# A two-layer cross-attention, FFN and experts kernel: f32 experts' inner layer, masks added by TensorE, maxima turned by TensorE, LayerNorm's end on VectorE

### What is the reference?

```python
# x, ctx: (64, 128, 256) f32; 16 heads of 16; ln = LayerNorm without weights
x = x + attn0(ln(x), ctx, mask)          # biases on q, k, v, o; masked scores -> -1e9
x = x + ffn0(ln(x))                      # relu(h @ Wq1.T + b1) @ Wq2.T + b2, Wq = ternary of W; F = 1024
x = x + attn1(ln(x), ctx, valid_len)     # no biases; keys at or past the length -> -1e6
y = ln(x)
base  = y @ W_base + b_base
h     = relu(y @ Wd1[e] + bd1[e])        # 8 experts, inner width 64
recon = h @ Wd2[e] + bd2[e]
idx   = argmin_e mean((recon - y) ** 2)  # one expert for each batch entry
x = x + base + relu(y @ Wa_down[idx] + ba_down[idx]) @ Wa_up[idx] + ba_up[idx]
```

### Which lines change?

- The mask of layer 0: TensorE writes -1e30 times a 0/1 matrix (`hide_q`, `hide_k`) into the bank of a quad, and the scores are added to it; VectorE's combined add and maximum become a plain reduction as in layer 1, and GpSimd's product with `keep` after the exponential goes.
- The maxima's transposes: a matmul with an f16 identity into banks `M0`, `M1`, a copy by ScalarE and one transfer, in place of VectorE's transpose and four transfers.
- LayerNorm's end (`normalise`): VectorE, as (x - mean) * rstd; the `shifts` steps go, and rows without any key get a huge variance instead of a factor of zero.
- The experts' inner layer: `hd` and `Wd2` stay f32, two experts on the two halves of the partitions; the f16 splits (`split_high`, `split_low`, the copies in `hd_relus`, `hd_lows`) go.
- The bias of v is folded into that of o once, by a matmul (`fold`); ScalarE copies both layers' v.
- Weights, biases, masks and x are laid out so that each is one transfer with a contiguous run for each partition; keys 1 have a wait of their own.
- All five order tables are new; the first lines of two are shown.

```diff
 SP_ORDER = """
-weights 0; load_mask 0; load_x 0; load_ctx 0; store_zeros; weights 2; load_mask 1; weights 1; load_x 1; weights 3
-load_ctx 1; spill 0 1 0; load_x 2; spill 0 0 0; stack 0 1 0; stack 0 0 0; store_lengths; spill 0 1 1; spill 0 0 1
...
+weights 0; load_mask 0; load_ctx 0; weights 1; load_ctx 1; weights 7; weights 3; load_x 0; weights 8; load_mask 1
+spill 0 1 0; load_x 1; weights 5; weights 6; spill 0 0 0; weights 9; stack 0 1 0; stack 0 0 0; weights 2; load_ctx 2
...
 PE_ORDER = """
-count 0; keys 0 0; values 0 0; turn 0 0; queries 0 0; count 1; keys 0 1; turn 0 1; queries 0 1; values 0 1
-scores 0 0 0; scores 0 0 1; scores 0 0 2; scores 0 0 3; scores 0 0 4; scores 0 0 5; scores 0 0 6; scores 0 0 7
...
+count 0; keys 0 0; keys 0 1; turn 0 0; count 1; queries 0 0; turn 0 1; queries 0 1; fold; keys 1 0; scores 0 0 0
+scores 0 0 1; scores 0 0 2; scores 0 0 3; values 0 0; scores 0 0 4; keys 0 2; scores 0 0 5; scores 0 0 6
...
+        WEIGHTS = (
+            ("k0", wk[0][:], halves(wk0)),
...
+            ("experts", wd1s[:].rearrange("p k e r -> p (k e r)"), wd1),
+            ("experts", wd2s[:].rearrange("p m d -> p (m d)"), wd2),
...
             def load_mask(p):
                 mask_q.done(sp, p - 1)
-                sp.dma_start(mq_ld[:], mqv[:, PB * p:PB * p + PB, :]).then_inc(mask_loaded[p % 2], 16)
                 mask_k.done(sp, p - 1)
-                sp.dma_start(mt_ld[:], mtv[:, PB * p:PB * p + PB, :]).then_inc(mask_loaded[p % 2], 16)
+                sp.dma_start(m_ld[:].rearrange("p n b t -> p (n b t)"), masks[p]).then_inc(mask_loaded, 16)
...
-            def apply_mask(p, j):
...
+            def copy_max(l, p, b):
+                m_turned[l].done(act, p, b)
+                if p:
+                    act.wait_ge(m_landed[l][b], 16 * p)
+                nc.scalar.activation(mrows[:, l, b], bank[f"M{b}"][0:2 * H, 0:P], ACT.Copy).then_inc(m_rows[l].sem, 1)
...
             def hd_relus(p, j):
                 hd_ready.done(act, p, j)
-                act.wait_ge(weights_passed, 6)
-                if j:
-                    hd_low.done(act, p, 1)
-                else:
-                    hd_low.done(act, p - 1)
+                loaded["columns"].done(act, 0)
                 rec_ready.done(act, p - 1, 2 * j + 1)
                 for m in range(2):
-                    nc.scalar.activation(hd[:, m], bank[f"hd{j}"][:, m * T:m * T + T], ACT.Relu, scale=H_DOWN,
-                                         bias=bd1s[:, 2 * j + m:2 * j + m + 1]).then_inc(hd_relu.sem, 1)
-                for m in range(2):
-                    hd_relu.done(act, p, 4 * j + m)
-                    for s in range(2):
-                        half = slice(R * s, R * s + R)
-                        ins = nc.scalar.activation(hs[half, 2 * (2 * j + m) + s], hd[half, m], ACT.Copy)
-                    ins.then_inc(hd_relu.sem, 1)
+                    n = 2 * j + m
+                    nc.scalar.activation(hd[:, n], bank[f"hd{j}"][:, m * T:m * T + T], ACT.Relu,
+                                         bias=column("bd1")[:, n:n + 1]).then_inc(hd_relu.sem, 1)
...
+            def normalise(s, p, b):
                 pow_done[s].done(dve, p)
...
+                T_ready[s].done(dve, p - 1)
+                nc.vector.tensor_scalar(xn[:, s, b], xr[:, p, b], mv[:, s, b, 0:1], rstd[:, s, b:b + 1], ALU.subtract,
+                                        ALU.mult).then_inc(normed[s].sem, 1)
...
             def maximum(l, p, j):
                 b, half, s = j // 4, j % 4 // 2, j % 2
...
-                bias_ready.done(dve, p, b)
-                for a in range(4):
-                    h = half * UH + s + 2 * a
-                    ins = nc.vector.tensor_tensor_reduce(
-                        out=S[:, a * P:a * P + P], in0=S[:, a * P:a * P + P],
-                        in1=bias0[:, p % 2, b], scale=1.0, scalar=-3e38,
-                        op0=ALU.add, op1=ALU.max, accum_out=mx[:, l, b, h:h + 1])
-                ins.then_inc(max_done[l].sem, 1)
+                nc.vector.reduce_max(mx[:, l, b, half * UH + s:half * UH + s + UH - 1:2],
+                                     SB[j % 2][:].rearrange("p (a t) -> p a t", a=4), AX.X).then_inc(max_done[l].sem, 1)
...
-            def hd_lows(p, m):
...
+            def hide(dst, hidden):
+                nc.tensor.matmul(dst[:], neg_ident[:], hidden.unsqueeze(1).to_broadcast([P, 4, P]), start=True, stop=False,
+                                 skip_group_check=True)
...
             def scores(l, p, j):
                 b, half, s, r = j // 4, j % 4 // 2, j % 2, ring(l, p)
                 S = claim(f"S{j % 2}", max_done[l], p, j)
+                if l == 0:
+                    q_hidden.done(pe, p)
+                    hide(S, hide_q[:, p % 2, b])
...
                     ins = nc.tensor.matmul(S[:, a * P:a * P + P], qs[0:MASK_ROW + 1, r, h, t0:t0 + P],
-                                           ks[0:MASK_ROW + 1, r, h, t0:t0 + P], start=True, stop=True)
+                                           ks[0:MASK_ROW + 1, r, h, t0:t0 + P], start=(l == 1), stop=(l == 1 or a == 3),
+                                           skip_group_check=True)
                 ins.then_inc(s_ready[l].sem, 1)
...
+            def turn_max(l, p, b):
+                dst = claim(f"M{b}", m_rows[l], p, b)
+                m_low[l].done(pe, p, b)
+                nc.tensor.matmul(dst[0:2 * H, 0:P], m16[:, l, b].rearrange("p n h -> p (n h)"), ident16[:], start=True, stop=True).then_inc(m_turned[l].sem, 1)
...
             def reconstruct(p, m):
                 dst = [claim(f"rec{2 * m + s}", diffed, p, 2 * m + s) for s in range(2)]
-                hd_low.done(pe, p, m)
-                pe.wait_ge(quant, 9)
+                hd_relu.done(pe, p, m)
+                loaded["experts"].done(pe, 0)
                 for k in range(KD):
-                    for n, part in enumerate((wd2h, wd2l)):
-                        for s in range(2):
-                            ins = nc.tensor.matmul(dst[s][:, k * T:k * T + T], part[:, 2 * m + s, k * P:k * P + P],
-                                                   hs[:, 2 * m + s], start=(n == 0), stop=(n == 1))
+                    for s in range(2):
+                        half = slice(R * s, R * s + R)
+                        ins = nc.tensor.matmul(dst[s][:, k * T:k * T + T], wd2s[half, m, k * P:k * P + P], hd[half, m],
+                                               start=True, stop=True)
                 ins.then_inc(rec_ready.sem, 1)
```

More of the change, by code:

```diff
@@ L111 @@
[L111 to L120, removed]
@@ new lines @@
+squares 1 0; exps 1 3 0; exps 1 3 1; exps 1 3 2; exps 1 3 3; squares 1 1; exps 1 3 4; squares 1 2; squares 1 3
+a_relus 0; exps 1 3 5; exps 1 3 6; exps 1 3 7; copy_xT 3 2; squares 1 4; squares 1 5; squares 1 6; squares 1 7
+hd_relus 2 0; squares 2 0; hd_relus 2 1; squares 2 1; squares 2 2; a_relus 1; squares 2 3; squares 2 4; squares 2 5
+copy_xT 3 3; squares 2 6; squares 2 7; hd_relus 3 0; squares 3 0; hd_relus 3 1; squares 3 1; squares 3 2; squares 3 3
+squares 3 4; squares 3 5; squares 3 6; a_relus 2; squares 3 7; a_relus 3
@@ new lines @@
+add_ffn 3; statistics 2 3; epsilons 2 3; turn_out 1 1 0; normalise 2 3 0; normalise 2 3 1; maximum 1 2 0
+maximum 1 2 1; invert 1 1 0; maximum 1 2 2; maximum 1 2 3; turn_back 1 1 0; turn_out 1 1 1; max_high 1 2 0
+invert 1 1 1; max_low 1 2 0; maximum 1 2 4; turn_back 1 1 1; maximum 1 2 5; add_att 1 1; statistics 3 1
+maximum 1 2 6; epsilons 3 1; low 1 0 3; maximum 1 2 7; max_high 1 2 1; normalise 3 1 0; normalise 3 1 1
+max_low 1 2 1; differences 0 0; differences 0 1; differences 0 2; differences 0 3; turn_out 1 2 0; differences 0 4
@@ new lines @@
+scores_t 0 0 1; scores 0 1 4; scores 0 1 5; scores_t 0 0 2; scores_t 0 0 3; keys 0 3; mix 0 0 0; turn 0 2
+scores 0 1 6; turn_max 0 0 1; turn_max 0 1 0; queries 0 2; scores_t 0 0 4; scores_t 0 0 5; scores 0 1 7
+scores_t 0 0 6; scores_t 0 0 7; count 2; turn_max 0 1 1; mix 0 0 1; scores_t 0 1 0; values 1 0; scores_t 0 1 1
+scores_t 0 1 2; output 0 0; scores_t 0 1 3; scores_t 0 1 4; values 0 2; scores_t 0 1 5; scores_t 0 1 6; turn 0 3
+mix 0 1 0; queries 0 3; scores 0 2 0; scores_t 0 1 7; count 3; scores 0 2 1; turn 1 0; mix 0 1 1; scores 0 2 2
@@ new lines @@
+scores 1 2 3; mix 1 1 1; scores 1 2 4; hidden 0 0; scores 1 2 5; turn_max 1 2 0; turn 2 3; output 1 1; scores 1 2 6
+queries 1 3; scores_t 1 2 0; scores_t 1 2 1; scores 1 2 7; hidden 0 1; reconstruct 0 0; turn_max 1 2 1
+scores_t 1 2 2; scores_t 1 2 3; reconstruct 0 1; mix 1 2 0; reconstruct 0 2; reconstruct 0 3; scores_t 1 2 4
+turn 3 1; scores_t 1 2 5; scores 1 3 0; scores 1 3 1; values 1 3; scores 1 3 2; scores 1 3 3; hidden 1 0
+scores 1 3 4; scores_t 1 2 6; scores 1 3 5; scores_t 1 2 7; scores 1 3 6; losses 0; scores 1 3 7; mix 1 2 1
@@ new lines @@
+reconstruct 1 0; turn_max 1 3 0; turn_max 1 3 1; hidden 1 1; reconstruct 1 1; scores_t 1 3 0; scores_t 1 3 1
```

(141 more changed lines are left out.)

513 lines of the change are left out of this document (209 added, 304 removed), and 7 rows, old and new, of the table _ARGS.

### What did one profiled run look like?

The page is one execution under the profiler, slowest core; times in us unless marked ns, Lnnn a source line. Parts: engine busy times, 40 slices in busy tenths (PEclk is TensorE's granted clock), DMA queues, the critical chain, the costliest instruction groups (busy, mean ns, idle before and its releaser), DMA issues.

```text
span 268.3 us, 5607 instructions; the slowest of 8 cores (262.1 to 268.3 us)
## 1 busy us (share of the span) xinstructions
PE 209.9 (78%) x1884; PEld 168.6 (63%) x1884; DVE 211.3 (79%) x704; ACT 160.6 (60%) x385; POOL 151.3 (56%) x153
## 2 busy tenths in 40 slices
PE   0583842989869897869979999899898898775952
PEld 0462721868758686658758788788677676553631
DVE  3445696889999999997795777789999997968721
ACT  8127450450668746784661595577887997697711
POOL 4860234766868877876933453234555666675520
PEclk9996775579979999999958999999999999999777
DMA  5798769781656337706403332463000211112021
GB/s 122 191 265 270 191 136 218 82 260 46 165 127 161 98 85 105 156 4 189 88 1 118 81 84 81 121 158 82 1 3 1 65 42 31 29 39 61 1 81 56
DMA packets 34702, 27.45 MB, mean 102 GB/s; under 512 B 10225, under 2 KB 31474, under 8 KB 34674
## 3 DMA queue, kind: packets, MB, share of 16 engines
q1 hardware_dynamic: 34162, 25.52, 39.4%
q0 software_dynamic: 512, 1.58, 2.1%
HBM read 19.62 MB, written 7.34 MB: 101 GB/s over the span
## 4 chain that ended last, share of the span: by engine, by line
DVE 34%; PE 31%; issue 10%; DMA 9%; ACT 9%; POOL 4%; SPq 2%; POOLq 0%; ACTq 0%; DVEq 0%
DVE psum L1019 6%; DMA ctxT<-in_ctx 5%; DVE hs L1114 5%; PE psum L1234 4%; PE psum L1222 4%; PE psum L1287 4%; ACT dif L870 3%; PE psum L1260 3%; PE psum L1299 3%; DVE shift L943 3%; POOL pT L672 3%; DVE dif L1122 3%; PE psum L1273 2%; PE psum L1335 2%; DVE mx L1019 2%
## 5 line engine op out<-in xcount | busy, mean ns | idle before, releaser
L803 ACT ACTIVATE pT<-psum 128x512 f32<-128x512 f32 x64 | 35.9, 595 | 36.5 <-PE psum L1273 36.3
L672 POOL TENSOR_TENSOR pT<-pT,keep 128x512 f32<-128x512 f32 x32 | 43.5, 1380 | 12.7 <-ACT pT L803 11.7
L703 POOL TENSOR_TENSOR dif<-xT,bd2s 128x512 f32<-128x512 f32 x32 | 34.0, 1081 | 8.9 <-ACT dif L870 7.2
L1260 PE MATMUL psum<-ks,qs 65*128 65x128 f16 x256 | 26.4, 241 | 13.9 <-DVE mx L1019 6.4
L1019 DVE CUSTOM_DVE_ANT_0 psum<-psum,bias 128x128 f32<-128x128 f32 x128 | 32.4, 320 | 2.7 <-PE psum L1260 2.7
L1260 PEld LDWEIGHTS psum<-ks,qs 65*128 65x128 f16 x256 | 19.0, 107 | 20.4 <-DVE mx L1019 9.6
L731 ACT ACTIVATE xn<-xr,shift,rstd 128x256 f32<-128x256 f32 x32 | 17.8, 594 | 19.9 <-DVE shift L943 19.7
L870 ACT ACTIVATE dif<-dif 128x256 f32<-128x256 f32 x64 | 25.8, 406 | 5.5 <-DVE dif L1122 5.2
L657 POOL TENSOR_TENSOR rstd<-veps,mhalf 128x2 f32<-128x2 f32 x16 | 11.3, 709 | 30.8 <-DVE veps L928 23.4
L1273 PE MATMUL psum<-qs,ks 67*128 67x128 f16 x256 | 23.2, 225 | 5.3 <-DMA qs<-mrows 2.1
L1222 PE MATMUL psum<-ctxT,wk 128*128 128x256 f32 x64 | 20.5, 477 | 6.0 <-DMA ctxT<-in_ctx 6.0
(11 more groups left out here) (113 smaller groups left out, 512.2 us busy)
## 6 DMA issues: line engine op xcount, KB each, us to landing
scr<-packed SPq DMA_DIRECT2D x24, 256.0 KB, 2.7
ks<-scr SPq DMA_DIRECT2D x16, 256.0 KB, 4.0
qs<-scr SPq DMA_DIRECT2D x8, 512.0 KB, 4.9
xr<-in_x SPq DMA_DIRECT2D x4, 256.0 KB, 6.4
ctxT<-in_ctx SPq DMA_DIRECT2D x4, 256.0 KB, 5.4
dif<-in_w1t SPq DMA_DIRECT2D x1, 1024.0 KB, 9.3
hhl<-in_w2t SPq DMA_DIRECT2D x1, 1024.0 KB, 13.1
qs<-mrows SPq DMA_DIRECT2D x64, 2.0 KB
```

The costliest lines, as they stand in the source:

```text
L672: nc.gpsimd.tensor_tensor(blk, blk, keep[:, p % 2, j // 4].unsqueeze(1).to_broadcast([P, 4, P]), ALU.mult).then_inc(masked.sem, 1)
L703: nc.gpsimd.tensor_tensor(dif[:, e % 4], xT3[:, p % 2], bd2s[:, e].unsqueeze(2).to_broadcast([P, KD, T]), ALU.subtract).then_inc(targeted. ...
L803: nc.scalar.activation(pT[:, j], XB[j % 2][:], ACT.Exp, scale=SCALE).then_inc(exp_done[l].sem, 1)
L1260: ins = nc.tensor.matmul(S[:, a * P:a * P + P], qs[0:MASK_ROW + 1, r, h, t0:t0 + P], ks[0:MASK_ROW + 1, r, h, t0:t0 + P], start=True, stop ...
```

### How long did it take before?

| what | value |
|---|---|
| three runs | 268.3, 272.81, 271.26 us; median 271.26 us |
| the profiled execution | 268.3 us, which is also its span; cores 262.1 to 268.3 us |
| busy over the span | TensorE 209.9 us (78%), VectorE 211.3 (79%), ScalarE 160.6 (60%), GpSimd 151.3 (56%) |
| 0 to 47 us | TensorE busy 22.2 us, VectorE 26.7 us |
| 47 to 235 us | TensorE busy 167.1 us of 188, VectorE 166.7 us |
| 235 to 268 us | TensorE busy 20.8 us of 33, VectorE 18.0, ScalarE 18.3 |
| HBM traffic | 19.62 MB read, 7.34 MB written; 34,702 packets |
| TensorE's waits on VectorE, 80 to 235 us | 9.8 us in six groups, the longest wait 2.3 us |

### What happened to the run time?

The kernel now needs 4.7% less time.

The changed kernel takes 257.7 us (median of four runs, 256.01 to 259.51) against 270.52 us for the kernel before, measured beside it: a ratio of 0.9528, 95% interval 0.9434 to 0.9623, so about 12.8 us less. The profiled execution is the one of 258.04 us; the spans of its cores are 252.9 to 256.2 us.

What follows compares the result with a forecast made beforehand. The prediction took the middle to be bound by TensorE, start and end by waits; 8 + 6 + 3 + 5 = 22 us off 268.3 to 271.3 gave about 248 us, range 237 to 259.

Steps and rivals of the forecast that it cites:

- the start: Start of the kernel: first projection about 8 us earlier, plus 6 us counted from cheaper layer-0 maxima on VectorE.
- the middle: Middle, bound by TensorE: its sum grows about 8 us, about 10 us of its waits on VectorE go; 3 us gained.
- The 13.20 us context piece: Start: context transfer in the chain behind many small transfers; asking earlier, with one transfer per weight, gains about 8 us.
- The 6 us of cheaper maxima: Start: layer-0 maxima at 1.56 us per quad against 0.66 plain; 14 us less on VectorE, 6 counted.
- The mis-sized term: Middle: about 10 us of TensorE's waits on VectorE go, against about 8 us of added TensorE work.
- The way to 277 us: Rival: mask matmuls lengthen the middle 0.4 us each, f32 saves nothing, orders queue; chance of over 2% slower 0.02.
- The price of the f32 reconstruction: Middle, TensorE: f32 inner layer as 64 matmuls of 0.25 us, 16 us, replacing 2 x 12.9 us; 10 us back.
- The mask matmuls: Middle, TensorE: 64 added matmuls of 512 columns, estimated 0.25 to 0.4 us each, 16 to 25 us.
- End: End: last pairs' hidden rows skip a copy and a subtraction, 0.67 us per VectorE half; 5 us gained.

### Why was the prediction right, and where its steps were not?

The forecast of 248 us, in a range of 237 to 259, held the measured 257.7 us near its upper edge: the direction was right, but 22 us were forecast where 12.8 came. That the sum lands in the range is partly luck: the start (up to the first transposed score matmul), counted as 14 us gained, lost 6, and the middle (from there to the last one), counted as 3, gave 12.6.

**The main cause.** The experts' inner layer in f32 made most of the gain. Alone, in the old orders and with the mask work left as it was, it took 258.54 us, ratio 0.9561; the mask matmuls alone took 264.0 us, ratio 0.9809; both together 254.96 us, ratio 0.9408. The whole change is at 0.9528; the intervals of the last two overlap (0.933 to 0.9486 and 0.9434 to 0.9623). So these two parts give all of the gain, and none shows from the rest of the change (new orders, maxima turned by TensorE, LayerNorm's end on VectorE, the folded bias, the new layouts), whose pieces were not tried one by one. By medians over the cores the experts' part took 5.5 us off the end (51.4 to 45.9), 3.0 us off the stretch where attention and experts overlap (39.3 to 36.3) and 3.2 us off the stretch before it. The first two have their mechanism in the traces: 21.4 us of VectorE's subtractions and 13.2 us of ScalarE's copies were in the way of the reconstruction, and where attention and experts overlap VectorE was busy for 37.73 of 39.30 us. From 178 us to 262 us the subtractions alone were 15.6% of the kernel's chain of waits. The 3.2 us ahead of the experts stay open: VectorE was busy 9.1 us less there (113.71 to 104.62), of which the one-time splitting of Wd2, 2.2 us on VectorE beside 1.9 on ScalarE, is only a part.

**Start: forecast 14 us gained, 6 us lost.** This is the step that failed. It was said that one transfer for each weight and the context asked for earlier bring the first projection forward by 8 us, and that cheaper maxima save 6 more. The first keys did start sooner, but by 2.4 us (7.6 us against 10.0), and the first scores came at 38.9 us against 33.7. The 13.20 us context piece in the old chain is the second pair's: it ends at 24.64 us, and the first projection stood at 10.0. In the old order TensorE takes the second pair's projections first and reaches the first scores behind them without a pause; but these scores also need the first pair's queries, spilled to DRAM and read back, and that path ended at nearly the same time (with the mask part alone TensorE waited 0.18 us there for the read-back). Bringing the context forward could not gain more than the slower of the two.

The 6 us of cheaper maxima did not come either, for two reasons. Their price was too high: 1.56 us for a quad of the old kind adds up durations of instructions that overlap. In the trace of the kernel before the eight quads of the first pair took 8.5 us on VectorE, 1.07 each, and with the mask part alone they took 6.0, so a pair saves 2.5 us and not 7. And the start did not hang on them alone. From the first scores to the first transposed ones it took 13.8 us by the medians over the cores in the kernel before, 14.1 with the mask part alone and 14.1 after. With the mask part alone VectorE was done with the first pair's maxima at 40.2 us, and TensorE then waited 8.1 us for the read-back of the second pair's queries, whose scores stand ahead in its order. Once VectorE's work was shorter, a transfer ended last.

In the new order ScalarE writes constant rows for 7.29 us (12.03 to 19.3) between the first keys and the copy of x's transpose, and the first queries then ran at the lower of TensorE's two clock levels (granted 0.50, which is 1.2 GHz) after it had idled 2.30 us:

```profile
17.70:19.80 2.10, 2.04 (x9) 1.53 (x9) 1.16 (x5) 0.00 (x1) 0.73 (x1) 1.00 0.92 258
```

in the kernel before, and after

```profile
20.00:23.80 3.80, 3.78 (x8) 2.52 (x8) 0.88 (x2) 0.81 (x2) 0.69 (x2) 0.50 1.00 330
```

With the constant rows moved ahead of the first keys, into idle time, the first scores came at 35.7 us and the kernel took 254.99 us. The first transposed scores still come at 50.2 us (median of the cores) against 46.5 in the kernel before, and 3.2 of these 3.7 us are there at the first scores (35.9 against 32.7). That run's chain of waits names two pieces: the write of the first queries to DRAM, and behind the first scores a stop of VectorE for GpSimd's `gam`, with six of the pair's eight maxima behind it:

```profile
22.87 6.50 DMA scr<-packed
...
41.21 0.15 DVE L843 TENSOR_SCALAR gam<-gam 128x1 f32<-128x1 f32 x1 [3.22 <-POOL gam L678]
```

What each of them costs was not tried.

**Middle: forecast 3 us gained, 12.6 came.** TensorE's sum was to grow by about 8 us. Over the whole span it grew by 7.5, but not where it was forecast: by 0.6 in the middle (152.25 to 152.85), by 9.0 in the start (22.25 to 31.21, with 131 instructions in place of 94 and some of them at half clock), and it fell by 2.1 at the end. The mis-sized term is what TensorE's waits are worth. They were counted as 10 us against 8 us of work. In fact its idle time in the middle fell by 13.2 us, and the clock rose from 0.94 to 1.00. That pays for up to 0.06 x 170.7 = 10 us of work, an estimate from the two rows of the profiles, and was not counted at all. In the kernel before, a wait on VectorE cost twice. TensorE around one of them (stretch, its length, TensorE's busy time, ..., granted clock third from the end):

```profile
131.00:133.50 2.50, 2.47 (x48) 1.76 (x44) 1.52 (x4) 1.64 (x4) 2.50 (x4) 1.00 0.00 0
133.50:135.90 2.40, 0.07 (x4) 0.04 (x2) 2.37 (x4) 0.65 (x2) 1.70 (x2) 0.89 0.00 0
135.90:142.00 6.10, 6.10 (x26) 4.85 (x27) 4.48 (x12) 3.74 (x8) 2.27 (x2) 0.50 0.01 1
```

It idled for 2.3 us and then worked for 6 us at half clock, at 100% busy. The way to 277 us, on which each mask matmul lengthens the middle, did not come: with the mask part alone the stretch from the first to the last transposed scores took 160.7 us by the medians over the cores, in place of 168.3. Of its terms only queueing in the new orders shows, and that in the start.

**The price of the f32 reconstruction: right by two errors.** It was put at 16 us from 64 instructions of 0.25 us. The kernel after has 128 such instructions, since every f32 matmul appears as two, which would have been 32 us at the price of the hidden layer's. It took 17.1 us, because the two experts of a pair stand on the two halves of the rows and their matmuls overlap (below).

**The mask matmuls** were put at 0.25 to 0.4 us; the groups list 13.2 + 12.2 us for 64, 0.40 us each, in times that overlap their successors', and they stand about 0.22 us apart in the chain of waits when TensorE runs without a break. The first is the upper end of the range, the second lies just under its lower end.

**End: forecast 5 us, measured 5.5** (50.5 to 45.0), for the reason given: hidden rows without a copy and a subtraction. The experts' part alone took as much off (51.4 to 45.9 by the medians).

Against the two parts in the old orders, the rest of the change, new orders included, makes the stretch before the experts 2.7 us shorter by the medians over the cores (119.2 against 121.9) and the overlapping one 1.1 us longer, but loses 5.4 us in the start. Put the other way, old work under the new orders took 299.9 us (mask work back on VectorE and GpSimd) and 289.59 us (experts' inner layer back in f16 parts), against about 270 us for all of the old work in the old orders: an order fitted to one set of durations can't be judged with another.

### What carries over to other kernels?

Price a part by adding it alone to the old order as well as by taking it out of the new one: here the second gave 30 and 20 us above the kernel before, and only the first told which part made the gain. Count a wait of a nearly full TensorE with the half-clock stretch that follows it, and not as idle time alone. In a start that runs through a chain of transfers, look up what each engine does between the first result and the copy that the next step needs; 7.29 us of constants written there held up that copy by 1.9 us and the first scores by about 3 us (38.8 against 35.9 by the medians); written while the first load was under way they delayed nothing, and the first keys still started at 7.6 us.

### What did the runs show of the hardware?

f32 matmuls of 64 rows, alternating between the upper and the lower half of the rows and between two PSUM banks, took 17.1 us for 128 instructions, 0.13 us each, against 15.5 us for 64 instructions of 128 rows with the same 256 columns, 0.24 us each. A single one lasts as long either way (median 376 and 379 ns), so it is the overlap that differs. Eight of either kind in the kernel after:

```profile
232.87 1.99 PE L1269 MATMUL psum<-xT,wd1s 128*128 128x256 f32 x8
...
237.32 1.13 PE L1281 MATMUL psum<-hd,wd2s 64*128 64x256 f32 x8 [0.53 <-DVE dif L1028]
```

The Trainium skill, TensorE: Matmul & The Clock Gate, Part 3 (Packing small matmuls), says that matmuls on different row groups of the array run at the same time. The 1.13 us in place of 1.99 agree.

Some very short VectorE instructions were stretched while GpSimd worked. In the kernel before, two operations on 128x2 elements took over 1 us each, beside two GpSimd subtractions, and the second ended with them at 135.2 us (VectorE and GpSimd in one stretch of the timeline):

```profile
132.93 2.27 POOL L709 TENSOR_TENSOR hhl<-work,hhl 128x512 f16<-128x512 f32 x2
133.00 1.10 DVE L941 TENSOR_TENSOR rstd<-rstd,lenpos 128x2 f32<-128x2 f32 x1 [0.97 <-POOL rstd L657]
134.14 1.07 DVE L943 SCALAR_TENSOR_TENSOR shift<-mv,rstd 128x2 f32<-128x2 f32 x1
```

These two are what the wait above hung on: the next maximum stood behind them. With the mask part alone (GpSimd's product gone, VectorE's maxima plain reductions) the 16 `shift` instructions took 4.7 us, 0.29 each, in place of 9.8, 0.62 each; with the experts' part alone, which keeps the product, they took 8.6. The Trainium skill, SBUF — State Buffer, section SBUF: two separate sides, describes a port pair that VectorE (with two inputs from SBUF) and GpSimd hold for a whole instruction, one at a time. The halved duration agrees with it; how much of the mask part's 1.9% came this way, and how much by the cheaper maxima, was not told apart.
